# First expert group's rows, slots, parts and selections loaded and formed during the last turns of layer 0's embedding and attention, in the pixel buffer's place

## The chip, the cores and the metric

The kernel runs on one core of one Trainium2 chip. The metric is the device time of one execution in microseconds (us); the time shown is the median of several runs.

## The reference

A two-layer vision tower over 64 images of 3x196x196. What matters here is the first layer:

```python
h = _L0_tok_ref(x, W, b, token, pos)            # 14x14 patches -> 196 tokens of 128, + class token, + pos
h = h + _L0_attn_ref(_layernorm(h))             # softmax(exp(-dist2)) @ x, per image
h = h + _L0_ffn_ref(_layernorm(h), Wg, W1, b1, W2, b2)
h = h + _L1_attn_ref(_layernorm(h), ...)        # Toeplitz token mixing
h = h + _L1_ffn_ref(_layernorm(h), ...)         # mixture of experts

def _L0_ffn_ref(x, Wg, W1, b1, W2, b2):         # E = 8 experts, 49 tokens each per image
    S = softmax(x @ Wg); G, I = top_k(S^T, k)
    ex = take_along_axis(x, I)
    out = gelu(ex @ W1 + b1) @ W2 + b2
    return zeros.at[I].add(G * out)
```

## The kernel before

`tower` runs five stages, each a block of its own with a barrier of all engines between two blocks: `setup`, `embed_and_attend`, `experts`, `values_and_mix` and `finish`. Images are worked on in NG = 8 groups of GI = 8. The order of work on each engine is written out by hand; each engine works through its instructions in that order and waits on semaphores.

**embed_and_attend** (L275 on). A loop over turns g runs on TensorE, ScalarE (ACT) and VectorE (DVE); in turn g it does the attention of group g, the pixels of groups g+1 and g+2, and what is left of group g-1. On ACT `cut_pair` copies a group's pixels out of the buffer `pixels` (two halves, one for odd and one for even groups; L704), `take_rows` (L710) brings the tokens back as rows, `turned` (L716, L718) and `turned1` (L736) copy transposes, `weights` (L726, L729) makes the exponentials and `normalise` (L744) the second layer norm, `xn1`. On DVE `first` (L842, L845) takes statistics, `second` (L859 to L863) normalises, `distance` (L874) reads the dot products, `residual` (L883, L885) adds the attention, `top` (L93 to L97) does a piece of the search for the largest gates. On GpSimd (POOL) `rstds` (L460 to L467) makes the roots and `three_parts` (L476 to L486) splits the squared lengths; in a turn `rstds` runs four times before and four times after the second `three_parts`. SyncE (SP) issues every DMA: in each turn the next pixels, `store` of the attention output `h1` (L418) and of `xn1` (L420) of the group before, and in turns 6 and 8 `chosen` (L121), which stores the chosen tokens' numbers of 16 images in `slots`. The last group, 7, has its attention in turn 7; there are no pixels left to cut in that turn. The block's last wait is that of SP for the stores of group 7.

**experts** (L1033 on). For each group `select` (DVE, L1452, two instructions an image) compares the wanted tokens' numbers with the row's own number and so makes a 0/1 matrix; `normed_high` (ACT, L1317) and `normed_low` (POOL, L1179), four instructions each a group, split the rows of `xn1` into two parts; `fetch` (TensorE, L1257, four matmuls an image) multiplies the parts with the matrix, and `fetched` (DVE, L1458) copies the gathered columns to `expert_in`. `hidden` (L1223) and `output` (L1230) are the two layers of an expert, between them ACT's Gelu (L1350). `fetch` of group g+1 runs inside `body(g)`; only group 0's fetches, `fetch(-1, b)`, run ahead of `body(0)`. For that group SP issues at the start of the block `want(0, 0)` (L1130), `normed(0)` (L1122), `want(0, 1)`, `residual(0)` (L1125), then for group 1 `normed(1)`, two `want(1, h)` and `residual(1)`, and then the weights of layer 1. TensorE first turns the gates of the last two parts (`part_turn`, L113) and the bias rows (L1297), waits for ACT's copy of these (`bc`, L1322), makes the `tables` of the first two parts (L1265), and then runs the eight fetches. ACT has group 0's four `normed_high` ahead of the bias copy in its order. DVE makes `select(0, 0)` and `select(0, 1)` ahead of copying the tables (L1404, L1405) and the other six between its copies of the fetched images.

Of the kernel before, what the change touches and what calls it, by code (L numbers as in the profile page):

```python
# [2 lines left out]

# [61 lines left out]
EARLY = 2  # L65


def persistent(m):
# [4 lines left out]
        "idxf": m.sb("topk_idx_fp32", [D, NPART, KTOP]), "halves": m.sb("topk_halves", [D, NPART, 2, SLOT2]), "odd": m.sb("odd_even", [D, 2]),  # L73
        "w1": m.sb("e_w1", [D, E0, F0]), "w2": m.sb("e_w2", [D, E0, 2, D]), "brow": m.sb("e_bias_rows", [E0, 3, D]),
# [105 lines left out]
def coefficient_rows(nc, v, co, pmm, k):  # L180
# [6 lines left out]
    if k == 0:  # L187
        v.wait_ge(co["loads"], 16 * 12)
        v.wait_ge(co["iota"], 2)
        nc.vector.tensor_copy(co["posf"][:, :], co["posi"][:, :]).then_inc(co["iota"], 1)  # L190
        v.wait_ge(co["iota"], 3)
    else:
        v.wait_ge(co["mm"], k)
# [64 lines left out]
def setup(nc, m, t, keep, pixels, co):  # L258

    with ExitStack() as ctx:  # L260
# [8 lines left out]
        with nc.Block() as block:  # L269
# [13 lines left out]
            def _(pool):  # L283
# [6 lines left out]
                nc.gpsimd.iota(co["posi"][:, :], pattern=[[TP, 2]], base=0, channel_multiplier=1).then_inc(co["iota"], 1)  # L290

# [20 lines left out]
            @block.vector  # L312
            def _(v):
                nc.vector.memset(co["apad"][:, :, :], 0.0)

# [5 lines left out]
def embed_and_attend(nc, m, t, keep, pixels, co, front):  # L321
# [6 lines left out]
    with ExitStack() as ctx:  # L328
# [42 lines left out]
        px, px_in, wg_in = pixels["px"], pixels["in"], l.sem("wg_in")  # L371
# [37 lines left out]
        with nc.Block() as block:  # L409

            @block.sync
            def _(sp):
                sp.dma_start(wg[:, :], t["L0_ffn_Wg"]).then_inc(wg_in, 16)
                load_pixels(sp, t, pixels, 1, 1)
# [7 lines left out]
                for g in range(NG + 1):  # L422
                    if g + 2 < NG:
                        sp.wait_ge(cutr, JP * g + JP)
                        load_pixels(sp, t, pixels, g + 2, g % 2)
# [13 lines left out]
            def _(pool):  # L439
# [49 lines left out]
                for g in range(NG):  # L489
# [5 lines left out]
                    three_parts(g, 1)  # L495
                    if g == 0:
# [184 lines left out]
            def _(act):  # L681
# [70 lines left out]

                def body(g):
# [11 lines left out]
                    cut_pair(g + 1, 3)  # L765
                    pixels(g + 1, 2)
# [37 lines left out]
            def _(v):  # L804
# [104 lines left out]

                def body(g):  # L910
# [80 lines left out]
EK = E0 * KTOP  # L991
HALF = GI // 2

# [39 lines left out]
def experts(nc, m, t, keep, w, vx):  # L1033

    with ExitStack() as ctx:
# [8 lines left out]
        xr = l.sb("xn1_rows", [TP, GI, 2, D])  # L1044
        xp = l.sb("xn1_parts", [TP, 2, GI, 2, D], F32R)
        works = (keep["work"], l.sb("topk_work_last", [D, S]))
        wanted = l.sb("wanted_tokens", [TP, 2, HALF, EK])
        sel = l.sb("selection", [TP, GI, 2, EK], F32R)
# [8 lines left out]
        tci = l.sb("token_of_row_i", [TP, 2], I32)  # L1057
        tc = l.sb("token_of_row", [TP, 2])
# [17 lines left out]
        xin, xhr, xlr, selr = (l.sem(n) for n in ("xn1_in", "xn1_high_ready", "xn1_low_ready", "selection_ready"))  # L1076
        iin, hin = [l.sem(f"wanted_in{i}") for i in range(2)], [l.sem(f"h1_in{i}") for i in range(2)]
# [1171 lines left out]
```

## Time and profile before

| | before |
|---|---|
| median of 3 runs | 1479.29 us (1475.01 to 1480.0) |
| profiled execution | 1478.31 us |
| its span, first to last instruction | 1476.5 us |
| mean granted TensorE clock (of 2.4 GHz) | 0.954 |
| TensorE / DVE / ACT / POOL busy | 91% / 70% / 59% / 38% of the span |
| last turn of embed_and_attend, turn 7 | about 383 to 428 us |
| experts block up to its first `hidden` | 428.9 to 457.9 us |

The profile is read by stretches: its timeline lists the instructions of an engine in order of time, with the time that the engine stood idle before each and what ended that time; its table of windows gives, for chosen stretches, the busy time of every engine, the granted clock and what the DMA engines moved.

### The profile page before, as it was taken

How to read it: one execution, taken by the hardware profiler on the slowest of the kernel's cores; microseconds unless marked ns; L12 is line 12 of the kernel's file. 1: busy time of each engine (PE TensorE's matmuls, PEld its weight loads, DVE VectorE, ACT ScalarE, POOL GpSimd, SP SyncE). 2: the span in 40 equal slices, each digit the busy share in tenths (PEclk: the TensorE clock that was granted, in tenths of full speed). 3: DMA queues.
4: the chain of work that ended last, by engine and by line, in shares of the span. 5: the costliest groups of instructions: out<-in, count | busy, mean ns of one | idle time of the engine just before them, and what ended most of it. 6: DMA issues, size and time to landing. Idle time of an engine off the chain costs nothing. (4 is left out here: it accounts for less than half of the span.)

```text
span 1476.5 us, 29352 instructions
## 1 busy us (share of the span) xinstructions
PE 1340.6 (91%) x8974; PEld 1155.4 (78%) x8974; DVE 1035.8 (70%) x3968; ACT 868.8 (59%) x2014; POOL 563.2 (38%) x684
## 2 busy tenths in 40 slices
PE   1989999999859998999997699978999999999998
PEld 1978999999746666666765577768999999999997
DVE  0567778888748688788775674216777777777776
ACT  1657887777544778777778795114444444444443
POOL 1123332233312653446644000005555555555553
PEclk9999999999767999999998799988999999999999
DMA  5323353311144142324322544751111111111110
GB/s 172 159 101 125 109 167 126 127 40 46 45 117 135 52 123 68 97 84 120 101 66 67 140 119 142 238 163 28 45 37 48 36 44 45 35 48 36 44 38 16
DMA packets 171413, 130.91 MB, mean 89 GB/s; under 512 B 10325, under 2 KB 166276, under 8 KB 168628
## 3 DMA queue, kind: packets, MB, share of 16 engines
q1 hardware_dynamic: 171316, 129.70, 29.4%
q8 instruction: 50, 0.82, 0.2%
q14 instruction: 47, 0.39, 0.1%
HBM read 96.87 MB, written 32.81 MB: 88 GB/s over the span
## 5 line engine op out<-in xcount | busy, mean ns | idle before, releaser
L1948 PE MATMUL ps_f<-f_xnT_parts,l_wide 128*128 128x384 f32 x891 | 180.3, 346 | 1.6 <-DVE f_h L2180 1.6
L1936 POOL TENSOR_TENSOR f_lexp<-f_consts,f_lsub 128x24 f32<-128x24 f32 x33 | 137.9, 4178 | 87.4 <-DVE f_lsub L2126 87.4
L1948 PEld LDWEIGHTS ps_f<-f_xnT_parts,l_wide 128*128 128x128 f32 x891 | 151.7, 189 | 4.9 <-issue 1.8
L1183 POOL TENSOR_TENSOR expert_rows_parts<-expert_rows,expert_rows_parts 98x512 fp32r<-98x512 f32 x64 | 82.2, 1286 | 162.9 <-ACT expert_rows_parts L1373 161.7
L2036 ACT ACTIVATE f_gate<-ps_f 128x384 f32<-128x384 f32 x132 | 65.0, 492 | 108.8 <-PE ps_f L1948 107.7
L534 PE MATMUL ps_tokens<-pixelsT,patch_wT 112*128 112x224 f32 (+1 forms) x560 | 118.5, 358 | 1.3 <-ACT pixelsT L692 1.1
L1958 PE MATMUL ps_f<-l_down,f_hidden 128*128 128x128 f32 x792 | 110.2, 283 | 0.0
L534 PEld LDWEIGHTS ps_tokens<-pixelsT,patch_wT 112*128 112x128 f32 (+1 forms) x560 | 102.4, 191 | 3.2 <-ACT pixelsT L692 1.3
L1230 PE MATMUL ps_e_ring<-expert_hidden,e_w 128*128 128x392 f32 x256 | 95.9, 498 | 5.5 <-ACT expert_hidden L1350 5.5
L1223 PE MATMUL ps_e_hidden<-expert_in,e_w 128*128 128x392 f32 x256 | 100.1, 521 | 0.7 <-issue 0.7
L1958 PEld LDWEIGHTS ps_f<-l_down,f_hidden 128*128 128x128 f32 x792 | 96.0, 192 | 4.0
L1247 PE MATMUL ps_e_ring<-expert_rows_parts,onehot 98*99 98x256 f32 x512 | 78.0, 298 | 20.3 <-issue 13.1
L1350 ACT ACTIVATE expert_hidden<-ps_e_hidden,e_bias_cols 128x392 f32<-128x392 f32 x128 | 68.1, 586 | 46.1 <-PE ps_e_hidden L1223 46.1
L1247 PEld LDWEIGHTS ps_e_ring<-expert_rows_parts,onehot 98*99 98x99 f32 x512 | 68.1, 175 | 26.0 <-issue 16.4
L1230 PEld LDWEIGHTS ps_e_ring<-expert_hidden,e_w 128*128 128x128 f32 x256 | 47.0, 190 | 47.4 <-issue 18.6
L1669 PE MATMUL ps_v<-toeplitz,mixer_values 99*64 99x198 f32 (+1 forms) x1024 | 75.9, 295 | 7.7 <-DMA toeplitz<-scratch_apad 3.1
L1223 PEld LDWEIGHTS ps_e_hidden<-expert_in,e_w 128*128 128x128 f32 x256 | 51.3, 203 | 37.8 <-issue 7.0
L1368 ACT ACTIVATE expert_rows<-ps_e_ring,slot_gate 98x128 f32<-98x128 f32 x256 | 72.8, 366 | 10.8 <-PE ps_e_ring L1238 9.2
L460 POOL TENSOR_TENSOR ln_var_eps<-ln_meanvar,ln_eps 99x4 f32<-99x4 f32 x64 | 12.9, 202 | 173.6 <-DVE ln_meanvar L845 173.6
L1669 PEld LDWEIGHTS ps_v<-toeplitz,mixer_values 99*64 99x64 f32 x1024 | 59.9, 136 | 23.9 <-DMA toeplitz<-scratch_apad 15.2
L521 PE MATMUL ps_pixelsT<-ident,pixels_cut 112*112 112x112 f32 (+1 forms) x560 | 67.2, 269 | 12.1 <-POOL attn_weights L448 7.6
L2097 DVE TENSOR_TENSOR f_hidden<-ps_f,f_gate 128x384 f32<-128x384 f32 x132 | 72.6, 551 | 7.7 <-PE ps_f L1948 2.9
(234 smaller groups left out, 3446.1 us busy)
## 6 DMA issues: line engine op xcount, KB each, us to landing
pixels<-in_x SPq DMA_DIRECT2D x24, 1200.5 KB
toeplitz<-scratch_apad SPq DMA_DIRECT2D x128, 153.1 KB
wanted_tokens<-scratch_slots SPq DMA_DIRECT2D x16, 606.4 KB
scratch_h<-front_rows SPq DMA_DIRECT2D x8, 792.0 KB
scratch_xn<-xn SPq DMA_DIRECT2D x8, 792.0 KB
xn_rows<-scratch_xn SPq DMA_DIRECT2D x8, 792.0 KB
h_rows<-scratch_h SPq DMA_DIRECT2D x8, 792.0 KB
front_rows<-scratch_xs SPq DMA_DIRECT2D x16, 396.0 KB
```

What stands on the lines that cost most here:

```text
L534: x = nc.tensor.matmul(pO[:, 0:2 * ROWS], wT[0:n * PX, c, :], xT[0:n * PX, u % 2, c, :], start=c == 0, stop=c == len(CH) - 1)
L1183: nc.gpsimd.tensor_tensor(vp[:, b % 2, :, 1, :], vr_[:, b % 2, :, :], vp[:, b % 2, :, 0, :].bitcast(F32), ALU.subtract).then_inc(vlr, 1)
L1223: x = nc.tensor.matmul(hid[2 * (e % 2) + c][:, 0:GI * KTOP], w1[:, e, c * D:(c + 1) * D], ex[:, e, :, :].rearrange("p b k -> p (b k)"), st ...
L1230: x = nc.tensor.matmul(slot(f"out{e}")[:, 0:GI * KTOP], w2[:, e, c, :], hm[:, e % 2, c, :], start=c == 0, stop=c == 1)
L1247: x = nc.tensor.matmul(slot(f"spread{b}")[0:TP, q * 2 * D:(q + 1) * 2 * D], hot[:, b, j, q * TP:(q + 1) * TP], vp[:, b % 2, j, :, :].rearr ...
L1350: x = nc.scalar.activation(hm[:, e % 2, c, :], hid[2 * (e % 2) + c][:, 0:GI * KTOP], ACT.Gelu, bias=bcol[:, c, e:e + 1])
L1368: x = nc.scalar.activation(vr_[:, b % 2, j, :], slot(f"rows{b}")[0:SLOT2, j * D:(j + 1) * D], ACT.Copy, scale=slot_gate[:, bass.ds(c, 1)])
L1669: x = nc.tensor.matmul(o, mixer[0:TP, u * CPU + k, (2 * q + h) * B:(2 * q + h + 1) * B], toep[:, r, h, k, 0:SP - q * TP], start=q == 0, st ...
L1936: nc.gpsimd.tensor_tensor(lexp[:, :, :].rearrange("p j e -> p (j e)"), cons[:, 2, :], lsub[:, :, :].rearrange("p j e -> p (j e)"), ALU.pow ...
L1948: x = nc.tensor.matmul(psum(s)[:, 0:COL], w["wide"][:, a, c], xnp[:, b, :], start=p == 0, stop=p == 2)
L1958: x = nc.tensor.matmul(psum("down")[:, j * D:(j + 1) * D], gu[:, i, j * D:(j + 1) * D], w["down"][:, i, :], start=False, stop=i == NC1 - 1 ...
L2097: nc.vector.tensor_tensor(gu[:, i, :], psum(f"up{i}")[:, 0:COL], gs[:, i, :], ALU.mult).then_inc(read["up"], 1)
```

## The change

The buffers `xn1_rows`, `xn1_parts`, `wanted_tokens` and `selection` move out of `experts` into the place of `pixels`, which now lives until `experts` ends. The first half of the pixel place is free once group 6 is cut, the second once group 7 is. On SP, in turn 6 after `chosen`, the loads of group 0's rows and wanted tokens are issued. In turn 7, ACT makes the four high parts, DVE the eight selections (16 instructions), and POOL the four low parts, these after the second `three_parts` and ahead of the last four `rstds`. `experts` no longer does any of this for group 0; TensorE starts with four fetches there, then turns the gates and bias rows, makes the tables, and does the other four fetches; the wait for `bc` now stands behind them. SP starts with `residual(0)` and then group 1's loads. ACT starts with one Gelu on a single column (`warm`). The row numbers `tc` that the selections compare with are made in `setup`.

```diff
 def pixel_buffers(m):
-    return {"px": m.sb("pixels", [ROWS, 2, C, PX * IMG]), "in": [m.sem(f"px_in{i}") for i in range(2)]}
+    with ExitStack() as place:
+        px = Mem(m.nc, place).sb("pixels", [D, 2, C, PX * IMG])
+    m.sb("pixels_rest", [D, 2 * C * PX * IMG - (3 * 2 * GI * D + 3 * GI * EK)])
+    return {
+        "xr": m.sb("xn1_rows", [TP, GI, 2, D]), "wanted": m.sb("wanted_tokens", [TP, 2, HALF, EK]),
+        "xp": m.sb("xn1_parts", [TP, 2, GI, 2, D], F32R), "sel": m.sb("selection", [TP, GI, 2, EK], F32R),
+        "px": px[0:ROWS, :, :, :], "in": [m.sem(f"px_in{i}") for i in range(2)],
...
@@ embed_and_attend, SP
                     if g >= 6 and g % 2 == 0:
                         chosen(sp, t, keep, (g - 6) // 2)
+                    if g == NG - 2:
+                        sp.wait_ge(stored, 32 * (NG - 2) + 32)
+                        sp.wait_ge(cutr, JP * (NG - 1))
+                        normed(sp, t, views, 0)
+                        for h in range(2):
+                            want(sp, t, keep, views, 0, h)
@@ embed_and_attend, POOL
                     rstds(g, 3, True)
                     three_parts(g, 1)
+                    if g == NG - 1:
+                        for k in range(4):
+                            normed_low(nc, pool, views, 0, k)
                     rstds(g, 0, False)
@@ embed_and_attend, ACT (early_high does normed_high(0, k) in turn 7)
                     cut_pair(g + 1, 3)
+                    early_high(g, 0)
                     pixels(g + 1, 2)
...
                     cut_pair(g + 1, 4)
+                    early_high(g, 1)
...
                     cut_pair(g + 1, 5)
+                    early_high(g, 2)
                     turned(g, 1)
                     pixels(g + 1, 4)
                     co_copy(0)
                     cut_pair(g + 1, 6)
+                    early_high(g, 3)
                     weights(g, 0)
@@ embed_and_attend, DVE (early_select does select(0, b) in turn 7)
                     first(g, 1)
                     add_pos(g + 1, 0)
+                    early_select(g, 0)
                     pixels(g + 1, 2)
+                    early_select(g, 1)
                     second(g, 0)
                     second(g, 1)
                     add_pos(g + 1, 1)
+                    early_select(g, 2)
                     pixels(g + 1, 3)
+                    early_select(g, 3)
                     first(g, 2)
                     add_pos(g + 1, 2)
+                    early_select(g, 4)
                     top(g, 0)
                     first(g, 3)
                     distance(g, 0)
                     pixels(g + 1, 4)
+                    early_select(g, 5)
                     distance(g, 1)
                     second(g, 2)
                     scores(g - 2)
                     add_pos(g + 1, 3)
+                    early_select(g, 6)
                     second(g, 3)
                     distance(g, 2)
                     pixels(g + 1, 5)
+                    early_select(g, 7)
                     residual(g, 0)
@@ experts, SP
-                want(0, 0)
-                normed(0)
-                want(0, 1)
                 residual(0)
                 sp.wait_ge(xlr, 4)
-                normed(1)
+                normed(sp, t, px, 1)
@@ experts, PE
+                for b in range(4):
+                    fetch(-1, b)
                 for p in range(EARLY, NPART):
                     part_turn(nc, keep, p, hid[2][:, (p - EARLY) * SP:(p - EARLY) * SP + S])
...
-                pe.wait_ge(bc, 1)
                 pe.wait_ge(dv, 1)
                 for p in range(EARLY):
                     tables(p)
-                for b in range(GI):
+                for b in range(4, GI):
                     fetch(-1, b)
+                pe.wait_ge(bc, 1)
                 pe.wait_ge(keep["copied"], NPART)
@@ experts, ACT
-                for k in range(4):
-                    normed_high(0, k)
+                nc.scalar.activation(warm[:, :], ident[:, 0:1], ACT.Gelu)
                 act.wait_ge(bt, 1)
@@ experts, DVE
+                for b in range(4):
+                    fetched(-1, b)
                 v.wait_ge(keep["turned"], NPART)
...
-                select(0, 0)
-                select(0, 1)
                 part_tables(0, EARLY)
+                v.wait_ge(cst, 4)
+                v.wait_ge(dv, step(nc.vector.tensor_copy(tok[:, :], toki[:, :])))
+                for b in range(4, GI):
+                    fetched(-1, b)
                 v.wait_ge(tab, 1)
-                v.wait_ge(bc, 1)
-                for b in range(GI):
-                    if b + 2 < GI:
-                        select(0, b + 2)
-                    fetched(-1, b)
```

## Rows read from the trace of the kernel before

**Rows 1.** Timeline of TensorE: start, length, what, count [idle before <-what ended it].

```profile
428.87 0.89 PE L113 MATMUL ps_e_hidden<-ident,score 99*128 99x99 f32 x4 [2.47 <-PEq L409]
429.69 0.48 PE L1297 MATMUL ps_e_hidden<-ident,e_bias_rows 8*128 8x8 f32 x3
442.50 1.59 PE L1265 MATMUL ps_e_hidden<-pick_pair,topk_halves 128*98 128x64 f32 x8 [12.32 <-ACT e_bias_cols L1322]
443.85 2.96 PE L1257 MATMUL ps_e_ring<-selection,xn_parts 99*128 99x392 f32 x8
457.90 5.56 PE L1223 MATMUL ps_e_hidden<-expert_in,e_w 128*128 128x392 f32 x8 [0.71 <-issue]
...
464.86 1.48 PE L1223 MATMUL ps_e_hidden<-expert_in,e_w 128*128 128x392 f32 x4
...
481.85 1.88 PE L1257 MATMUL ps_e_ring<-selection,xn_parts 99*128 99x392 f32 x8
```

**Rows 2.** Timeline of SP, the issue of DMAs.

```profile
344.74 0.28 SPq L420 DMA_DIRECT2D scratch_xn<-xn  x1
...
379.40 0.29 SPq L418 DMA_DIRECT2D scratch_h<-front_rows  x1
```

**Rows 3.** Timeline of ACT at the start of the experts block.

```profile
440.19 2.18 ACT L1317 CAST xn_parts<-xn_rows 99x512 fp32r<-99x512 f32 x4 [12.79 <-DMA xn_rows<-scratch_xn]
...
460.96 1.28 ACT L1350 ACT_TABLE_LOAD   x1 [2.51 <-PE ps_e_hidden L1223]
462.26 1.07 ACT L1350 ACTIVATE expert_hidden<-ps_e_hidden,e_bias_cols 128x392 f32<-128x392 f32 x2
```

**Rows 4.** Timeline of POOL in the experts block.

```profile
440.96 4.96 POOL L1179 TENSOR_TENSOR xn_parts<-xn_rows,xn_parts 99x512 fp32r<-99x512 f32 x4 [11.60 <-ACT xn_parts L1317]
```

**Rows 5.** Timeline of DVE in the experts block.

```profile
435.65 1.43 DVE L1452 TENSOR_SCALAR selection<-wanted_tokens,token_of_row 99x392 fp32r<-99x392 f32 x4 [4.97 <-DMA wanted_tokens<-scratch_slots]
...
457.23 0.57 DVE L1458 COPY expert_in<-ps_e_ring 128x392 f32<-128x392 f32 x1 [0.88 <-PE ps_e_ring L1257]
...
483.05 1.28 DVE L1458 COPY expert_in<-ps_e_ring 128x392 f32<-128x392 f32 x2 [4.74 <-PE ps_e_ring L1257]
```

**Rows 6.** Windows: stretch, its us, PE, PEld, DVE, ACT, POOL busy, PEclk, DMA share, GB/s.

```profile
352.00:380.00 28.00, 27.42 (x198) 24.28 (x197) 25.00 (x103) 17.60 (x59) 6.63 (x18) 1.00 0.00 1
...
388.00:400.00 12.00, 12.00 (x50) 9.44 (x51) 7.49 (x33) 4.57 (x15) 3.30 (x10) 0.50 0.14 42
...
402.00:412.00 10.00, 9.11 (x63) 6.96 (x62) 8.50 (x38) 6.90 (x24) 2.87 (x7) 1.00 0.00 0
...
429.00:440.00 11.00, 1.18 (x7) 0.85 (x7) 2.53 (x9) 0.00 (x0) 0.36 (x5) 0.50 0.63 191
444.00:461.00 17.00, 14.82 (x38) 11.53 (x38) 14.78 (x34) 2.41 (x5) 7.10 (x6) 0.50 0.48 152
...
463.00:480.00 17.00, 16.99 (x51) 9.61 (x51) 15.31 (x67) 10.73 (x20) 0.00 (x0) 0.99 0.40 105
```

**Rows 7.** Timeline of DVE in turn 7.

```profile
383.84 1.11 DVE L859 TENSOR_SCALAR xn<-h,ln_meanvar,ln_rstd 99x128 f32<-99x128 f32 x4 [0.81 <-POOL ln_rstd L462]
...
392.23 0.76 DVE L874 TENSOR_SCALAR neg_half_dist<-ps_ring,neg_half_sq 99x198 f32<-99x198 f32 x2 [2.14 <-PE ps_ring L583]
...
400.63 0.18 DVE L883 RECIPROCAL row_inv<-row_sum 99x4 f32<-99x4 f32 x1 [1.48 <-PE ps_ring L596]
```

**Rows 8.** Timeline of ACT in turn 7.

```profile
383.50 0.49 ACT L736 COPY xn1T<-ps_ring 128x396 f32<-128x396 f32 x1 [0.65 <-PE ps_ring L560]
...
405.24 1.63 ACT L744 ACTIVATE xn<-front_rows,shift,ln_rstd 99x128 f32<-99x128 f32 x4
...
411.22 0.53 ACT L726 ACTIVATE neg_half_dist<-neg_half_dist 99x396 f32<-99x396 f32 x1 [1.62 <-DVE neg_half_dist L874]
```

**Rows 9.** Timeline of POOL in turn 7.

```profile
399.56 0.20 POOL L486 TENSOR_TENSOR neg_half_sq_parts<-neg_half_sq_rest,neg_half_sq_bf 99x8 f32<-99x8 f32 x1
...
403.37 0.20 POOL L460 TENSOR_TENSOR ln_var_eps<-ln_meanvar,ln_eps 99x4 f32<-99x4 f32 x1 [3.61 <-DVE ln_meanvar L845]
```

More of the change, by code:

```diff
@@ L65 @@
 EARLY = 2
+EK = E0 * KTOP
+HALF = GI // 2
 def persistent(m):
@@ L137, in pixel_buffers, with normed, want, normed_high @@
 def pixel_buffers(m):
-    return {"px": m.sb("pixels", [ROWS, 2, C, PX * IMG]), "in": [m.sem(f"px_in{i}") for i in range(2)]}
+    with ExitStack() as place:
[5 more added lines that the diff above has]
+        "px": px[0:ROWS, :, :, :], "in": [m.sem(f"px_in{i}") for i in range(2)],
+        **{n: m.sem(n) for n in ("xn1_in", "xn1_high_ready", "xn1_low_ready", "selection_ready")}, "wanted_in": [m.sem(f"wanted_in{i}") for i in range(2)],
+    }
+def normed(sp, t, px, g):
+    sp.dma_start(px["xr"][:, :, :, :], t["xn1"][g * GI:(g + 1) * GI].rearrange("b (t p) d -> p b t d", p=TP)).then_inc(px["xn1_in"], 16)
+def want(sp, t, keep, px, g, h):
+    sp.wait_ge(keep["stored"], 16 * (g // 2) + 16)
+    src = bass.AP(t["slots"].tensor, (g * GI + h * HALF) * EK, [[0, TP], [EK, HALF], [1, EK]])
+    sp.dma_start(px["wanted"][:, h, :, :], src).then_inc(px["wanted_in"][h], 16)
+def normed_high(nc, act, px, g, k):
+    if k == 0:
+        act.wait_ge(px["xn1_in"], 16 * g + 16)
+    b = slice(2 * k, 2 * k + 2)
+    nc.scalar.copy(px["xp"][:, 0, b, :, :], px["xr"][:, b, :, :]).then_inc(px["xn1_high_ready"], 1)
+def normed_low(nc, pool, px, g, k):
+    pool.wait_ge(px["xn1_high_ready"], 4 * g + k + 1)
+    b = slice(2 * k, 2 * k + 2)
+    nc.gpsimd.tensor_tensor(px["xp"][:, 1, b, :, :], px["xr"][:, b, :, :], px["xp"][:, 0, b, :, :].bitcast(F32), ALU.subtract).then_inc(px["xn1_low_ready"], 1)
+def select(nc, v, keep, px, g, b):
+    if b % HALF == 0:
+        v.wait_ge(px["wanted_in"][b // HALF], 16 * g + 16)
+    for q in range(2):
+        x = nc.vector.tensor_scalar(px["sel"][:, b, q, :], px["wanted"][:, b // HALF, b % HALF, :], keep["tc"][:, q:q + 1], None, ALU.is_equal)
+    x.then_inc(px["selection_ready"], 1)
 def load_pixels(sp, t, pixels, g, par):
@@ L751, in softmax, with early_high @@
                     nc.scalar.activation(lexp[:, :, :, :], lsub[:, :, :, :], ACT.Exp).then_inc(scr, 1)
+                def early_high(g, k):
+                    if g == NG - 1:
+                        normed_high(nc, act, views, 0, k)
                 def body(g):
@@ L1310, in _, with high @@
             def _(act):
-                def normed_high(g, k):
-                    if k == 0:
-                        act.wait_ge(xin, 16 * g + 16)
-                    if not (isinstance(g, int) and g == 0):
-                        act.wait_ge(exr, GI * (g - 1) + 2 * k + 2)
-                    b = slice(2 * k, 2 * k + 2)
-                    nc.scalar.copy(xp[:, 0, b, :, :], xr[:, b, :, :]).then_inc(xhr, 1)
-                for k in range(4):
-                    normed_high(0, k)
+                def high(g, k):
+                    act.wait_ge(exr, GI * (g - 1) + 2 * k + 2)
+                    normed_high(nc, act, px, g, k)
+                nc.scalar.activation(warm[:, :], ident[:, 0:1], ACT.Gelu)
                 act.wait_ge(bt, 1)
@@ L1374, in body @@
                         if b % 2 == 1 and ahead:
-                            normed_high(g + 2, b // 2)
+                            high(g + 2, b // 2)
                 for k in range(4):
-                    normed_high(1, k)
+                    high(1, k)
                 act.wait_ge(tab, 1)
@@ L1445, in normalise @@
                     x.then_inc(rr, 1)
-                def select(g, b):
-                    if b % HALF == 0:
-                        v.wait_ge(iin[b // HALF], 16 * g + 16)
-                    for q in range(2):
-                        x = nc.vector.tensor_scalar(sel[:, b, q, :], wanted[:, b // HALF, b % HALF, :], tc[:, q:q + 1], None, ALU.is_equal)
-                    x.then_inc(selr, 1)
                 def fetched(g, b):
@@ L2193, in tower @@
             keep.update(persistent(Mem(nc, first)))
+            pixels = pixel_buffers(Mem(nc, first))
             with ExitStack() as part:
                 keep.update(patch_weights(Mem(nc, part)))
-                pixels = pixel_buffers(Mem(nc, part))
                 co = coefficient_buffers(Mem(nc, part))
```

75 lines of the change are left out of this document (32 added, 43 removed).

## Prediction, written before the changed kernel ran

> **What bounds the kernel now.** I read the timelines of all engines across the barrier between embed_and_attend and experts first, because the moved work stands there. TensorE starts at 428.87, turns gates and bias rows, and then stands idle 12.32 us until ACT has copied the biases; only then come tables and fetches, and the first `hidden` starts at 457.90 [rows 1]. ACT's copy is that late because the four `normed_high` ahead of it wait 12.79 us for the rows of group 0, which land at about 440.1 [rows 3]. In those 11 us the DMA engines moved 191 GB/s [rows 6]. DVE too waits for its DMA, 4.97 us [rows 5]. So 29.03 us (428.87 to 457.90) go by for about 15 us of TensorE's own work, and the wait that ends last is a transfer. From 463 to 480 TensorE works without a gap, and DVE then waits 4.74 us for the next fetches [rows 5, 6]: the stage behind runs by its engines, not by a transfer that ends at a fixed time, so what is won ahead of it should move the end by as much.
>
> Next I read turn 7, where the work goes. It is a chain from DVE to POOL, TensorE, ACT and back: DVE waits 0.81 us for a root, 2.14 us for dot products, 1.48 us for a mix [rows 7]. TensorE's granted clock matters in both places: half (1.2 GHz) from 388 to 400, full (2.4 GHz) from 402 to 412, half again from 444 to 461 although TensorE was busy 14.82 of these 17 us, full again from 463 on [rows 6].
>
> **Part 1, the boundary.** Removed: the wait of 12.32 us, and DVE's selections between the fetches. What is left on TensorE, at the half clock of the rows: a fetch is half of 2.96, 1.48 us; four make 5.92; the gate turns 0.89; the bias turns 0.40 (0.48 less the overlap); the tables 1.59; four fetches 5.92; together 14.7 us [rows 1]. From the start of DVE's copy of the last image to the first `hidden` it was 457.90 less 457.23, 0.67 us [rows 1, 5]. Together 15.4 us from TensorE's start. Three fetches wait for a copy of an earlier image to free their buffer, but a copy (0.57) is shorter than the fetch (1.48) that runs beside it, so I add nothing. DVE's table and number copies fall under TensorE's tables and fifth fetch. Without any change in turn 7, `hidden` starts at 428.87 + 15.4 = 444.3, which is 13.6 us earlier.
>
> **Part 2, turn 7 on DVE.** Sixteen selections at 1.43/4, 0.36 us each [rows 5], are 5.7 us, in eight pairs of 0.72. Pairs 0 and 1 (1.43) meet the idle 0.81 ahead of `second`: 0.6 us late, and this is on the chain. Pairs 2, 3 and 4 (2.14) stand ahead of the last statistics and meet the 2.14 idle before `distance`: covered with nothing to spare. Pair 5 goes between two distances, pair 6 before `second(7,3)`, pair 7 into the 1.48 us before `residual(7,0)` [rows 7]; TensorE is at its mix until then, so they shift nothing more. Chain: +0.6 us.
>
> **Part 3, turn 7 on ACT and POOL.** A high part takes 2.18/4, 0.55 us [rows 3]. Each of the four falls into a wait of ACT, of which the first, 0.65 us, is the shortest [rows 8]: nothing. The four low parts take 4.96 us [rows 4] and stand between `three_parts` and `rstds(7,0)`. POOL ends `three_parts` at 399.8 and idles to 403.37 [rows 9]; pair 6 and the 0.6 move that end to 401.1, and with the low parts POOL is busy until 406.1. The root began at 403.37 and `normalise(7,0)`, which needs its shift, at 405.24, 1.9 us later [rows 8, 9]: now 408.0. Queued behind this wait on ACT are the weights of images 4 to 7, and TensorE's mixes wait for those. ACT has 1.62 us idle before the weights at 411.22 [rows 8]; 2.8 late less 1.6 leaves 1.2 us. So turn 7 ends 1.2 us later, DVE's 0.6 included. Bounds: nothing, if all falls into idle time (below nothing is out, as no work leaves the turn), and 5.7 + 2.2 + 5.0 = 12.9 us if each instruction lay on the chain. I take 1.2, as the rows show a wait beside each.
>
> **Part 4, queues.** SP issues three loads in turn 6 behind the store of 344.74; its next is that of 379.40 [rows 2], and the DMA engines were empty from 352 to 380 [rows 6]. Three such loads took 11 us at the boundary, so they are covered by 28 us. If that cover were gone, the store of `h1` would be late and `residual(7,0)`, which waits for it, as well. At the boundary SP now issues `residual(0)`, then group 1's rows, twice 792 KB (1.62 MB): 8.5 us at 191 GB/s [rows 6], or 12.6 us if I scale the 1.43 MB of wanted tokens and rows that took 11.1 us before [rows 3]. ACT must have them by 13.7 us, three high parts ahead of the last copy: covered by 1.1 us at the worst end. Shared with group 1's wanted tokens (1.24 MB more, 15 to 17 us) they would hold the first Gelu by up to 2.3 us. DVE's first use of those tokens comes at about 20 us.
>
> **Part 5, clock and table.** The first two `hidden` took 5.56 us at the half clock; at full clock one is 1.48 [rows 1], two 2.96. In turn 7 the clock rose at about 401 after TensorE had worked without a gap since 388; in the fetches it had gaps (2.2 us in 17) and stayed at half until 463 [rows 6]. The 14.7 us before `hidden` are now without a gap, so I take the full clock there: 2.6 us more. At full clock the table load of 1.28 us [rows 3] would stand in the path (1.48 + 1.28 + 1.07 exceeds 2.96); the `warm` Gelu keeps it out, which at half clock is worth nothing.
>
> The Trainium skill, "TensorE: Matmul & The Clock Gate", Part 1, says that the gate opens after the engine has been kept busy, and that the warm-up is an amount of time, not a number of matmuls. The trace agrees only in part: the old fetches stayed at half clock with 87% busy [rows 6]. By that rule the rise would come within the fetches, which is rival C.
>
> **Sum** against the execution's own time: 1478.31 - 13.6 + 1.2 - 2.6 = 1463.3 us. That time lies 1.8 us above its span and 1.0 us below the median of the runs, so it can stand for them.
>
> **Rivals.**
> B, the clock is still at half for the first two `hidden`: 12.4 us are won, 1465.9. For it: the clock is at half at the barrier, and its rise came late both times.
> C, the clock rises early in the fetches: one is then 0.94 (1.88/2), not 1.48 [rows 1]; seven of eight win 3.8 us more: 1459.5. Against it: the clock in the old fetches.
> D, turn 7 gives back more: held by the roots behind the low parts, ACT lets mixes and residuals slip by all 5.0 us of these instead of 1.2: 1467.1. Against it: ACT's idle 1.62.
> E, slower: selections and low parts open gaps in TensorE's work, so that its clock stays at half through turn 7. All 12.9 us are then serial, and the 9.11 us of matmuls from 402 to 412 take up to twice as long: 1478.3 - 16.2 + 12.9 + 9.1 = 1484.1. It decides from the point where turn 7 grows by over 16.2 us. Against it: the waits that cover the selections.
> F, the gain is taken back behind: DVE's selections in `body(0)` wait for group 1's tokens, and the fetches after 480 for those. It begins to cost when they land some 8 us later than worked out (3 us to their use, 4.74 of DVE's wait), and takes all from 23 us later: about 1478. Against it: the rate in rows 6.
>
> **Chances.** Forecast 0.49 (own range 1460.5 to 1465.5), B 0.17, C 0.12, D 0.12, E 0.05, F 0.05. The range of 1458 to 1470 takes in B, C, and D up to 8 us; E and F are left out. A measurement of this kernel can tell 0.3%, 4.4 us, from no change: faster 0.90, same 0.05, slower 0.05.
>
> **What would show it.** In the profile after: no DMA ends a wait of TensorE, ACT or DVE in the first 15 us of experts; TensorE starts there at about 430; the first `hidden` comes 15.4 us later, and two of them take 3.0 us; DVE's wait before `second(7,0)` is gone; `normalise(7,0)` stands at about 408. I would be wrong through a second table load before the first expert's Gelu, through ACT waiting for group 1's rows, or through low parts of much over 1.24 us.

## The result, and the profile after

| | before | changed |
|---|---|---|
| median | 1478.62 us (1475.01 to 1480.0, 4 runs) | 1464.44 us (1463.87 to 1464.92, 4 runs) |
| profiled execution, its span | 1478.31, 1476.5 us | 1463.87, 1462.0 us |
| mean granted clock | 0.954 | 0.962 |

The ratio of the changed kernel to the kernel before is 0.9898, with a 95% interval of 0.9877 to 0.9919: 14 to 15 us faster. The forecast of 1463.3 us lies 1.1 us below the median. As the stretches show, it came that close because errors of both signs cancelled.

TensorE's timeline from the end of turn 7 to the first experts, changed kernel (start, length, line, what, count, idle before and what ended it); the rows of before that answer to these are [rows 1]:

```profile
434.96 5.56 PE L1310 MATMUL ps_e_ring<-selection,xn_parts 99*128 99x392 f32 x16 [2.91 <-PEq L457]
440.32 0.55 PE L118 MATMUL ps_e_hidden<-ident,score 99*128 99x99 f32 x4
440.80 0.35 PE L1352 MATMUL ps_e_hidden<-ident,e_bias_rows 8*128 8x8 f32 x3
441.08 0.91 PE L1318 MATMUL ps_e_hidden<-pick_pair,topk_halves 128*98 128x64 f32 x8
441.80 3.08 PE L1310 MATMUL ps_e_ring<-selection,xn_parts 99*128 99x392 f32 x16
445.90 2.87 PE L1276 MATMUL ps_e_hidden<-expert_in,e_w 128*128 128x392 f32 x8 [1.01 <-DVE expert_in L1500]
449.06 1.55 PE L1283 MATMUL ps_e_ring<-expert_hidden,e_w 128*128 128x392 f32 x4 [0.29 <-ACT expert_hidden L1400]
```

The wait of 12.32 us is gone and no DMA ends a wait of TensorE. The first four fetches take 5.56 us, the last four 3.08: the clock rises between them. ACT and, below, POOL in the same kernel; before, these are [rows 3, 4, 8, 9]:

```profile
412.01 1.65 ACT L801 ACTIVATE xn<-front_rows,shift,ln_rstd 99x128 f32<-99x128 f32 x4 [2.09 <-POOL shift L521]
...
434.77 1.28 ACT L1370 ACT_TABLE_LOAD   x1 [1.72 <-PEq L457]
...
444.46 2.18 ACT L169 CAST xn_parts<-xn_rows 99x512 fp32r<-99x512 f32 x4 [3.10 <-DMA xn_rows<-scratch_xn]
447.85 2.02 ACT L1400 ACTIVATE expert_hidden<-ps_e_hidden,e_bias_cols 128x392 f32<-128x392 f32 x4 [1.21 <-PE ps_e_hidden L1276]
```

```profile
405.26 4.95 POOL L175 TENSOR_TENSOR xn_parts<-xn_rows,xn_parts 99x512 fp32r<-99x512 f32 x4
410.17 0.20 POOL L514 TENSOR_TENSOR ln_var_eps<-ln_meanvar,ln_eps 99x4 f32<-99x4 f32 x1
```

The table load now stands at the block's start, off the path. Group 1's rows landed at 444.4, 9.4 us after TensorE's start. In turn 7 the root of the first pair follows the low parts at once, at 410.17, and ACT waits 2.09 us for it. What that did to TensorE shows in its timeline, and in the windows of the same moments (columns as in [rows 6]):

```profile
413.70 0.50 PE L638 MATMUL ps_ring<-xnT 128*99 128x198 f32 x2
414.13 0.37 PE L640 MATMUL ps_ring<-neg_half_sq_rows,image_mask 24*99 24x198 bf16 x2
416.33 5.38 PE L653 MATMUL ps_ring<-xn,attn_weights 99*99 99x128 f32 x32 [1.82 <-ACT attn_weights L786]
```

```profile
412.00:414.00 2.00, 2.00 (x14) 1.47 (x12) 1.51 (x6) 1.99 (x5) 0.00 (x0) 1.00 0.00 0
414.00:416.00 2.00, 0.50 (x4) 0.16 (x2) 1.97 (x12) 1.94 (x10) 0.76 (x2) 1.00 0.00 0
416.00:417.00 1.00, 0.67 (x4) 0.70 (x5) 0.97 (x5) 0.97 (x5) 0.83 (x3) 0.76 0.00 0
417.00:418.00 1.00, 1.00 (x7) 1.00 (x6) 0.93 (x6) 1.00 (x5) 0.00 (x0) 0.50 0.00 0
```

TensorE waits 1.82 us for the weights behind `normalise`, its clock falls to half behind that gap, and the last two sets of mixes (16 matmuls each) run mostly at half clock. They took 5.38 us together. In the kernel before, the same two sets took 2.00 and 2.28 us, and a gap of 2.10 us lay between them:

```profile
409.90 2.00 PE L596 MATMUL ps_ring<-xn,attn_weights 99*99 99x128 f32 x16
414.01 2.28 PE L596 MATMUL ps_ring<-xn,attn_weights 99*99 99x128 f32 x16 [2.10 <-ACT attn_weights L729]
```

Measured from the store of group 6, the third set starts 2.6 us later than before, but the fourth follows it without a wait. What the third set's slow matmuls cost is read from DVE, whose next residual, `residual(7,2)`, had no wait in the kernel before and waits for this set in the changed one (before, then changed):

```profile
413.81 0.17 DVE L883 RECIPROCAL row_inv<-row_sum 99x4 f32<-99x4 f32 x1
```

```profile
419.89 0.18 DVE L948 RECIPROCAL row_inv<-row_sum 99x4 f32<-99x4 f32 x1 [1.46 <-PE ps_ring L653]
```

That residual is 2.3 us later behind the store of group 6 (36.70 against 34.41): 0.8 us that DVE was late already, and this wait of 1.46 us. By an estimate from these rows, a third set at full clock (2.00 us from 416.33) would have ended before DVE was ready at 418.43, so nearly all of the 1.5 us is the clock, and not the delay itself.

All profiles, cut at the same instructions, in us. "Up to turn 6" ends at the issue of the store of `h1` of group 5; "turn 7" is from the store of group 6 to that of group 7; "barrier" from there to TensorE's first instruction in experts; then from that to the first `hidden` and on to the first `output`; the sum is of the last four.

```
                            up to     turn 7  barrier  to first  to first  sum    span
                            turn 6                     hidden    output
before                      337.27    38.31   11.16    29.03     5.57      84.07  1476.5
before, again               338.04    38.37   11.07    27.99     5.56      82.99  1475.2
changed                     341.05    40.61   11.16    10.94     3.16      65.87  1462.0
changed, second             338.12    40.43   11.15    10.99     3.16      65.73  1459.3
changed, third              337.87    41.41   10.96    10.28     3.17      65.82  1458.4
no warm Gelu                338.60    40.72   11.29    10.80     4.16      66.97  1459.5
turns first                 343.37    41.25   10.91    12.59     3.17      67.92  1466.8
group 1's rows first        338.90    41.38   10.95    10.29     3.16      65.78  1461.2
low parts late              338.90    42.76   11.53    14.31     3.17      71.77  1467.2
low parts between           344.34    39.34   10.96    11.10     3.16      64.56  1464.5
selections back             339.99    38.23   12.87    11.55     3.17      65.82  1460.4
loads only                  339.98    37.42   14.35    14.58     3.17      69.52  1464.2
between, selections in tail 341.12    37.39   10.99    10.97     3.17      62.52  1457.3
```

Between the two first profiles the balance is: 3.8 us later up to turn 6, 2.3 us longer in turn 7, nothing at the barrier, 18.1 us won up to the first `hidden` and 2.4 up to the first `output`; behind that the two agree within 0.1 us (1013.0 and 1012.9 to the end). That is 14.5 us, the difference of the spans. TensorE's next fetches in `body(0)` start 18.4 us behind the first `output` in both kernels, so nothing of the gain was given back there. But DVE's wait for them fell from 4.74 us to 0.46, and in a later profile of the changed kernel to nothing. That margin is used up, and a shorter TensorE between the first `hidden` and these fetches would now wait for DVE.

### The profile page after: what moved, and what is told of

Its sections match the earlier page's. It is cut to its first block and busy times, and to the rows that moved or that the text cites. A ratio compares the mean times of both kernels' runs of the same rounds, so it can differ in the third digit from the quotient of the medians.

```text
span 1462.0 us, 29356 instructions
## 1 busy us (share of the span) xinstructions
PE 1335.1 (91%) x8974; PEld 1154.7 (79%) x8974; DVE 1036.2 (71%) x3968; ACT 868.6 (59%) x2015; POOL 564.5 (39%) x684
## 5 line engine op out<-in xcount | busy, mean ns | idle before, releaser
L1276 PE MATMUL ps_e_hidden<-expert_in,e_w 128*128 128x392 f32 x256 | 96.7, 506 | 1.0 <-DVE expert_in L1500 1.0
L1707 PEld LDWEIGHTS ps_v<-toeplitz,mixer_values 99*64 99x64 f32 x1024 | 59.9, 136 | 23.1 <-DMA toeplitz<-scratch_apad 14.5
```

The source lines that it names most:

```text
L1276: x = nc.tensor.matmul(hid[2 * (e % 2) + c][:, 0:GI * KTOP], w1[:, e, c * D:(c + 1) * D], ex[:, e, :, :].rearrange("p b k -> p (b k)"), st ...
L1707: x = nc.tensor.matmul(o, mixer[0:TP, u * CPU + k, (2 * q + h) * B:(2 * q + h + 1) * B], toep[:, r, h, k, 0:SP - q * TP], start=q == 0, st ...
```

## The experiments

Each was profiled once; the times are medians of several runs beside runs of the kernel before on the same chip, whose range there was 1475.2 to 1484.7 us.

**The kernel before, again.**

> The kernel before, unchanged, for what an execution of it varies by. In the profile of the changed kernel everything up to turn 7 is already 3.8 us later than in that of before (the store of h1 of group 5 is issued at 341.05, not 337.27), though no instruction of that stretch was changed but two small ones in setup. Theory A (the first loads and the clock's phase vary from execution to execution): this profile has that store anywhere between 336 and 342 us, and the ratio to before is 1.000. Theory B (the new code costs it): 337.3 within 0.3 us, as in the first profile of before.

It was timed at 1478.07 us, ratio 0.9987 (0.9969 to 1.0005), with the store at 338.04: inside the range of theory A, outside that of B. The changed kernel says the same, for three executions of the changed kernel have the store at 341.05, 338.12 and 337.87. The 3.8 us of the first comparison belong to that execution. TensorE's first instruction came at 23.9 to 26.3 us in all profiles, by its first loads; the rest is the number of stretches at half clock between 80 and 123 us. These windows, first of the second and then of the first execution of the changed kernel, show it (clock third from the end):

```profile
100.00:110.00 10.00, 8.68 (x64) 7.63 (x64) 6.25 (x25) 5.72 (x15) 2.21 (x5) 1.00 0.01 2
110.00:120.00 10.00, 7.61 (x44) 7.31 (x44) 5.28 (x28) 5.53 (x14) 3.22 (x8) 0.83 0.00 0
```

```profile
100.00:110.00 10.00, 9.27 (x56) 8.08 (x57) 4.80 (x18) 5.49 (x15) 2.34 (x5) 0.83 0.00 0
110.00:120.00 10.00, 7.44 (x43) 7.22 (x41) 5.29 (x24) 2.74 (x8) 1.65 (x4) 0.66 0.01 2
```

**Low parts behind the roots of the second pair.**

```diff
                     three_parts(g, 1)
-                    if g == NG - 1:
-                        for k in range(4):
-                            normed_low(nc, pool, views, 0, k)
...
                     rstds(g, 1, False)
+                    if g == NG - 1:
+                        for k in range(4):
+                            normed_low(nc, pool, views, 0, k)
```

> The changed kernel, but POOL makes the four low parts behind the roots of the first two image pairs (after rstds(7,1)), where it idled 5.7 us, and not ahead of them. Store of h1(6) to store of h1(7) was 38.31 us before and 40.61 changed. Theory A (the low parts hold POOL's roots, these ACT's normalise and weights; TensorE waits 1.82 us for them and then runs the mixes at half clock): TensorE's wait is gone, no half clock in the mixes, the stretch falls to about 39.1 us (0.8 of DVE's selections are left), the kernel is 1.5 us faster than the changed one, about 1462.9. Theory B (the selections on DVE make the 2.3 us): the stretch stays at 40.6 us and the time at 1464.4.

Measured: 1467.11 us (1463.58 to 1469.04), ratio 0.9894 (0.9866 to 0.9923); turn 7 took 42.76 us, longer and not shorter. Up to the mixes theory A held: `normalise` follows the weights with no wait for POOL, and the third set of mixes starts 31.3 us after the store of group 6, where it was 30.5 before and 33.1 in the changed kernel. Then a cost appeared that neither theory had. DVE and POOL in this kernel:

```profile
415.53 0.60 DVE L109 CAST topk_idx_fp<-topk_idx 128x49 f32<-128x49 uint32 x1
416.06 2.53 DVE L112 TENSOR_SCALAR topk_halves<-topk_idx,odd_even 128x49 f32<-128x49 uint32 x2
418.51 1.46 DVE L112 TENSOR_SCALAR topk_halves<-topk_val,odd_even 128x49 f32<-128x49 f32 x2
419.89 0.16 DVE L948 RECIPROCAL row_inv<-row_sum 99x4 f32<-99x4 f32 x1
```

```profile
414.82 4.95 POOL L175 TENSOR_TENSOR xn_parts<-xn_rows,xn_parts 99x512 fp32r<-99x512 f32 x4
```

`part_slots` on DVE, two pairs of 0.39 us in the changed kernel, took 2.53 and 1.46 us while POOL made its low parts; the last pair ends 0.2 us after POOL does, and the residual behind it is late. The search beside it (L100, at 415.14) kept its 0.36 us. The Trainium skill ("SBUF — State Buffer", section "Who interferes with whom") says that a DVE instruction in its two-port mode and a GpSimd instruction exclude each other for the length of a whole instruction; the trace agrees, with copies and products of 49 columns that waited out low parts of 1.24 us; no view names the mode in which they ran.

The 14.31 us to the first `hidden` are of another kind. The block's code is that of the changed kernel, but the clock rose only 13.3 us after TensorE's start there, and all eight fetches ran at half.

**No warm Gelu.**

```diff
-                nc.scalar.activation(warm[:, :], ident[:, 0:1], ACT.Gelu)
```

> The changed kernel without the warm Gelu on one column. Theory A (with the full clock the table load stands between the first hidden and its Gelu): a table load of 1.28 us at the first expert's Gelu, and the first output starts 15.4 us after TensorE's start in the block, not 14.1; 1465.7. Theory B (it hides beside the second hidden, as before): the first output at 14.1 us as in the changed kernel, 1464.4.

Measured: 1462.16 us (1460.8 to 1468.44), ratio 0.9882 (0.9847 to 0.9916). The runs scatter by more than what is looked for, and the profile decides:

```profile
445.21 1.28 ACT L1399 ACT_TABLE_LOAD   x1 [0.70 <-PE ps_e_hidden L1276]
446.51 2.02 ACT L1399 ACTIVATE expert_hidden<-ps_e_hidden,e_bias_cols 128x392 f32<-128x392 f32 x4
```

The load stands between `hidden` and Gelu. From first `hidden` to first `output` it is 4.16 us and not 3.16, all of it TensorE's wait for ACT (1.29 us instead of 0.29): theory A in kind, 1.0 us in size. From TensorE's start to the first `output` that is 14.96 us, not 15.4.

**Gate turns, bias rows and tables first.** On DVE the four copies `fetched(-1, b)` go behind the table copies in the same way.

```diff
-                for b in range(4):
-                    fetch(-1, b)
                 for p in range(EARLY, NPART):
                     part_turn(nc, keep, p, hid[2][:, (p - EARLY) * SP:(p - EARLY) * SP + S])
...
-                for b in range(4, GI):
+                for b in range(GI):
                     fetch(-1, b)
```

> The changed kernel, but on TensorE the gate turns, bias rows and tables stand ahead of all eight fetches again, as in the kernel before, and DVE's copies in that order. Theory A (only TensorE's sum counts; the order matters for nothing but that no fetch waits): TensorE's start to first hidden stays within 0.6 us of the 10.94 of the changed kernel; 1464.4 to 1465.0. Theory B (the order pays: the fetches first give the clock its long matmuls at once): the clock rises later, more fetches run at half clock, 12 to 13 us to the first hidden, 1466.

Measured: 1466.04 us (1463.68 to 1468.68), ratio 0.989 (0.9862 to 0.9918); 12.59 us to the first `hidden`. The clock rose 7.6 us after TensorE's start and not 5.4, and a fetch waited 0.66 us for a copy. Since the clock rose after 13.3 us in the run with the low parts behind the second roots, in a block that had the code of the changed kernel, one profile can't say that the order did it. This stays open.

**Low parts between the roots.**

```diff
                     three_parts(g, 1)
-                    if g == NG - 1:
-                        for k in range(4):
-                            normed_low(nc, pool, views, 0, k)
...
                     rstds(g, 0, False)
+                    if g == NG - 1:
+                        for k in range(4):
+                            normed_low(nc, pool, views, 0, k)
```

> The changed kernel, but the four low parts stand on POOL between the roots of the first and of the second image pair (behind rstds(7,0)), where POOL waits 5.45 us and DVE has nothing that goes from SBUF to SBUF at its fast rate. Theory A (two separate costs of the low parts: ahead of rstds(7,0) they hold ACT and so TensorE; behind rstds(7,1) they block part_slots on DVE, whose two pairs of 0.39 us took 2.53 and 1.46): here neither, the stretch from the store of h1(6) to that of h1(7) is 39.1 us (38.3 before, 40.6 changed, 42.8 with the low parts behind rstds(7,1)), no DVE instruction of turn 7 is stretched, TensorE has no wait of 1.8 us for the weights; about 1.5 us faster than the changed kernel. Theory B (the low parts slow DVE wherever they stand): distances or statistics in their time are longer than 0.41 and 0.28 us each and the stretch stays above 40 us.

Measured: 1465.48 us (1463.95 to 1466.56), ratio 0.9898 (0.9878 to 0.9918). Turn 7 took 39.34 us (39.1 expected), and DVE's distances and statistics kept their lengths: theory A. The gap of 2.08 us now lies ahead of the fourth set, as in the kernel before. The sum is 64.56 us, 1.2 to 1.3 less than the three profiles of the changed kernel; the two profiles of the kernel before differ by 1.1 in theirs, so it is the rows of turn 7 that carry this reading. The medians don't show it: its profiled execution was 3.3 to 6.5 us later up to turn 6, in code that is the same, and the scatter of the times is of that size.

**The changed kernel, second and third.** No edit.

> The changed kernel again, for its own variation beside the others. Expected by all theories: turn 7's stretch 40.6 to 41.3 us as in the three profiles so far, TensorE's start in experts to first hidden between 10.8 and 14.3 us by the moment at which the clock rises; 0.990 of the kernel before.

> The changed kernel beside the two others on the same chip. All theories: 40.4 to 41.3 us for turn 7's stretch, 65.7 to 66.5 us from the store of h1(6) to the first output unless the clock rises late in the fetches, 0.990 of the kernel before.

1462.31 us (1460.73 to 1467.58), ratio 0.9887 (0.9863 to 0.991), and 1464.03 us (1460.19 to 1467.31), ratio 0.9901 (0.9876 to 0.9925). The sums 65.87, 65.73 and 65.82 agree within 0.15 us, while spans differ by 3.6. The parts of the sum agree less well: the third has 1.0 us more in turn 7 (41.41, just above the 41.3 expected), where the two slow sets took 6.87 us, and 0.7 less up to the first `hidden` (10.28, below the 10.8 expected), where the clock rose 4.3 us after TensorE's start. And the two profiles of the kernel before have 84.07 and 82.99, a difference of 1.1, of which 0.8 lie in TensorE's wait behind the transfer (12.32 and 11.51). So a difference of over 1.1 us between two sums is beyond what unchanged code showed, as long as the clock rises at the same place.

**Selections back in experts.** All eight `early_select(g, b)` of turn 7 are taken out, and on DVE in experts:

```diff
+                select(nc, v, keep, px, 0, 0)
+                select(nc, v, keep, px, 0, 1)
                 for b in range(4):
+                    select(nc, v, keep, px, 0, b + 2)
                     fetched(-1, b)
...
                 for b in range(4, GI):
+                    if b + 2 < GI:
+                        select(nc, v, keep, px, 0, b + 2)
                     fetched(-1, b)
```

> The changed kernel, but the eight selections of group 0 stand in the experts block again (two ahead, one ahead of each copy of a fetched image); loads, high and low parts stay early. Theory A (a selection pair of 0.72 and a copy of 0.57 an image are slower than a fetch at full clock and about as long as one at half): TensorE's first fetch 0.8 us after its place in the changed kernel, waits between fetches, 14 to 15 us to the first hidden instead of 10.9; turn 7 gets back 0.4 to 0.8 us; 2 to 3 us slower than the changed kernel. Theory B (DVE's selections hide beside fetches at the block's start): 11 to 12 us to the first hidden and the kernel is as fast or faster.

Measured: 1464.12 us (1462.15 to 1465.53), ratio 0.9894 (0.9867 to 0.992). Turn 7 is back at 38.23 us, TensorE's start is 1.7 us later, the fetches take 0.6 us more: the sum is 65.82, that of the changed kernel. Theory B holds. Moving the selections into turn 7 won nothing: what they saved in experts (2.3 us) they cost in turn 7 (2.4). It also shows that the low parts alone, without the selections ahead of them, cost turn 7 nothing (38.23 against 38.31 and 38.37). They did hold `normalise`, by 1.2 us and not 3.0; but TensorE then waits 0.85 us ahead of the third set and 1.21 ahead of the fourth instead of 2.10 once, the fourth set starts where it did before, and the clock stays full through both.

**Loads only.** The selections as in the last one, `early_high` and the low parts of turn 7 are taken out too, and in experts:

```diff
                 nc.scalar.activation(warm[:, :], ident[:, 0:1], ACT.Gelu)
+                for k in range(4):
+                    normed_high(nc, act, px, 0, k)
...
+                for k in range(4):
+                    normed_low(nc, pool, px, 0, k)
                 for k in range(4):
                     normed_low(nc, pool, px, 1, k)
```

> The changed kernel, but only the loads of rows and slots are early: high parts, low parts and selections of group 0 stand in the experts block, and turn 7 has none of them. Theory A (the transfer was the wait that ended last, 11 of the 29 us): turn 7 back at 38.3 us; in experts the first fetch waits for the table load, a high part and a low part, some 3 us, then low parts (1.24 each, for two images) and selections set the pace: about 17 us to the first hidden; 10 us faster than before, 4 slower than the changed kernel. Theory B (parts and selections were the larger share): more than 22 us to the first hidden.

Measured: 1467.25 us (1466.03 to 1468.06), ratio 0.9913 (0.9887 to 0.994). TensorE's first fetch came 3.2 us later than in the changed kernel and the first `hidden` 14.58 us behind it, 17.8 together, where theory A had 17 and B over 22. The sum is 69.52: 3.7 us more than in the changed kernel (4 expected) and 14.6 less than before (10 expected, which is the 14 us of the whole times less 4; but that 14 holds the 3.8 us that were chance). The early transfer is worth 14.6 us of the 18.2 that the whole change wins in the sum, the early parts the other 3.7, the early selections nothing. These shares are rough. The run keeps TensorE's new order and the warm Gelu, so that the 14.6 hold what these bring as well; against the second profile of the kernel before it is 13.5; and its clock rose over 6 us earlier in turn 7 than in the changed kernel, but in experts only 12.3 us after TensorE's start.

**Group 1's rows first.**

```diff
-                residual(0)
                 sp.wait_ge(xlr, 4)
                 normed(sp, t, px, 1)
+                residual(0)
```

> The changed kernel, but SP issues the rows of group 1 ahead of residual(0) at the start of experts. Theory A (ACT has group 1's rows in time either way; they landed 9.4 us after TensorE's start where 13.7 would do): first hidden to first output stays at 3.16 us, nothing changes but that ACT's high parts start some 4 us earlier. Theory B (the 0.29 us that TensorE waits for ACT before the first output comes from these late high parts): that wait goes, 2.9 us.

Measured: 1462.87 us (2 runs), ratio 0.989 (0.9854 to 0.9927). ACT's high parts start at 439.57, right behind the bias copy, 3.3 us earlier behind TensorE's start than in the changed kernel, and from first `hidden` to first `output` it is 3.16 us as before: theory A. The rows' landing bounded nothing.

**Low parts between, selections in the tail.** The low parts behind `rstds(g, 0, False)` as above, all `early_select` taken out, and on DVE:

```diff
                     top(g, 1)
+                    if g == NG:
+                        for b in range(GI):
+                            select(nc, v, keep, views, 0, b)
                     centre(g - 1)
```

> The changed kernel with the low parts between the roots of the first two image pairs, as in the run with that change, and the eight selections not in turn 7 but in turn 8 on DVE, where it waits 6.2 us for the last logits. Theory A (the cost of the moved work is that of its places alone): turn 7's stretch back at 38.3 us, from the store of h1(7) to TensorE's start in experts 11.2 us as in the changed kernel, 14.2 us to the first output: 63.7 us from the store of h1(6) to the first output, where the changed kernel has 65.9 and the one with only the low parts moved 64.6; 2.2 us faster than the changed kernel. Theory B (5.7 us of selections in a wait of 6.2 delay the last softmax, since the wait's end is on the path to the barrier): the last stretch grows by 0.5 us or more and the sum stays at 64.6.

DVE in this kernel:

```profile
422.64 5.42 DVE L183 TENSOR_SCALAR selection<-wanted_tokens,token_of_row 99x392 fp32r<-99x392 f32 x16
429.02 0.29 DVE L961 TENSOR_REDUCE logit_max<-ps_logits 99x16 f32<-99x128 f32 x1 [0.96 <-PE ps_logits L667]
```

All sixteen selections fit into DVE's wait for the last logits, and 0.96 us of it is left: theory A. Turn 7 took 37.39 us, the barrier stretch did not grow, and the sum is 62.52, 3.2 to 3.4 us less than the changed kernel's. The forecast was 63.7; turn 7 was shorter than even that of before by 0.9, and work put elsewhere can't do that. Its trace shows why: the clock rose 16.3 us behind the store of group 6 and not 22.5 as before, so that the first set of mixes took 1.98 us and not 3.62. The run with the loads only had the same early rise and 37.42 us with none of this work in turn 7. So of the 3.2 to 3.4 us some 0.9 are the clock's, and the parts between the roots cost turn 7 nothing. The time was 1462.15 us (1459.06 to 1468.73), ratio 0.9896 (0.9868 to 0.9923), against 1464.03 of the changed kernel beside it. By its stretches it beats the changed kernel, also without these 0.9 us; by the whole time the runs don't separate the two.

## Why the prediction was right, and where it was not

- **The wait that goes** (part 1): right. The rows of group 0 were the wait that ended last, and the run with only the loads early, in the new order on TensorE, has a sum 14.6 us shorter.
- **The way to the first `hidden`**, 15.4 us: too long. TensorE's order and counts were as listed, but I ran all of it at half clock. The clock rose 5.4 us after TensorE's start, so the last four fetches took 3.08 us and not 5.92, the tables 0.91 and not 1.59; against that, DVE's copies (0.57 and more) are then hardly shorter than a fetch (0.77) and TensorE waits 1.01 us for the last. 10.94 instead of 15.4 is 4.5 us more gain. This was rival C, which had 0.12 and should have had much more: the evidence against it, the old fetches at half clock, came from a stretch with gaps. Neither is it sure: of the ten profiles with this order on TensorE, the clock rose 4.3 to 6.1 us after TensorE's start in eight, and 12.3 and 13.3 us after it in the other two (loads only, low parts late). What decides between them stays open.
- **The two first `hidden`** (part 5): 5.57 fell to 3.16; 2.6 us forecast, 2.4 measured, the difference being a wait of 0.29 for ACT. The value of the warm Gelu is shown, 1.0 us.
- **Turn 7** (parts 2 and 3): 1.2 us forecast, 2.1 to 3.1 in the six profiles that have this turn 7. The DVE part was right (0.8 at the dots and at `residual(7,0)`; 0.6 was worked out). POOL's low parts held `normalise` by 2.98 us (2.8 worked out). The term that failed is what follows. I looked only at the time and let ACT's idle 1.62 us absorb it; but TensorE's third set of mixes waits for the weights ahead of that idle time, came 2.6 us late, and the clock, which the working of turn 7 left out, fell behind the gap while two sets were still to run. That is the 1.46 us that DVE waits for the third set, and with the 0.8 it makes the 2.3. The delay by itself was absorbed, by the gap of 2.10 us that stood ahead of the fourth set. So the start of it was rival D's, mixes held by roots behind the low parts, but the price was of rival E's kind, a gap that costs the clock, at a small part of its size.
- **The queues** (part 4): right. SP issued the early loads from 353.5 on with nothing behind them; group 1's rows landed 9.4 us after TensorE's start (8.5 to 12.6 given). I wrote that no DMA would end a wait in the first 15 us; one did, ACT's of 3.10 us for these rows. It cost nothing, as the run with these rows first shows. The bound of 17 us for rows that share the engines with the wanted tokens does not follow: the scaling by which I had 12.6 us for 1.62 MB gives 22 for the 2.86 MB of both. Nothing hung on it.
- **The sum**: turn 7 costed 1.1 us too low, the way from TensorE's start to the first `output` 4.3 us too long (18.4 against 14.1), and 3.8 us of chance ahead of turn 7 in that execution, which no step had. Together 0.6 us, the distance of 1463.3 from the profiled 1463.87. The executions of the changed kernel reach from 1460 to 1468 us, so a hit within 1 us is luck.
- **Slower, or no gain** (rivals E and F): neither was near. The shift passed through `body(0)` whole, but with little to spare: DVE's wait of 4.74 us, which rival F counted on as a margin, was down to 0.46.

## What to carry to other kernels

Move the transfer first: a stage that opens with its own loads waits for them in full, and here the early loads were some four fifths of the gain in the sum, and they did not lengthen turn 7. When work moves into idle time, ask for each engine who waits for the instruction *behind* the moved one, and look for a wait that ends the stage rather than one inside a chain: the same selections cost 2.4 us inside turn 7, with the low parts ahead of the roots, and nothing in the wait before the last logits. Where TensorE gets a gap, look at the clock behind it and at how much work is still to come there. And compare stretches between the same instructions: the sum over turn 7 and the start of experts agreed within 0.15 us in three profiles of the changed kernel and within 1.1 in two of the kernel before, where whole executions of the same kernel differed by 3 us and more. Even so, read the clock in each: in one profile its late rise alone made a stretch of this code over 3 us longer.

## What the runs showed of the hardware

- Low parts of 1.24 us on POOL held up pairs of 49-column `tensor_scalar` from SBUF to SBUF on DVE, 0.39 us each, to 2.53 and 1.46 us, but not the distances, which read PSUM, nor the searches. In the changed kernel the first onehots of `body(0)` show it too, while group 1's low parts run: three took 1.23, 1.05 and 0.98 us instead of 0.3, where the kernel before had one such, of 1.13. It is a part of what DVE's wait for the next fetches shrank by.

```profile
445.40 1.23 DVE L1459 TENSOR_SCALAR onehot<-token_iota,slot_idx 98x198 fp32r<-98x198 f32 x1
...
450.80 0.30 DVE L1459 TENSOR_SCALAR onehot<-token_iota,slot_idx 98x198 fp32r<-98x198 f32 x1
```

- It goes the other way too: POOL's small instructions in `three_parts`, 0.20 us each in the kernel before, took 0.32 and 0.37 us in the changed kernel beside a pair of selections on DVE (404.31 to 405.08).
- The same instructions at the start of experts met a clock that rose after 5.4 us in one execution and after 13.3 in another (10.9 and 14.3 us to the first `hidden`). A gap of 1.8 us in TensorE's work in turn 7 was followed by 3.4 us at half clock; in the third profile of the changed kernel the clock fell 0.4 us before the end of one of 2.1 us and stayed at half for 6.8. The kernel before had its gap of 2.1 us one set later, and its clock fell 1.5 us behind it. Where the wait came as 0.85 and 1.21 us with a set between (selections back), the clock stayed full until 4.8 us behind the second, inside the next gap, of 2.00 us. Between 80 and 123 us, too, executions of one kernel differed in the number of half-clock stretches, and by 3 us in time.
